# A fused adapted FFN on one core: weight loads released by other waits, the down projection's first wait placed ahead of its whole group, and the last adapter steps in another order

## The chip, the core and the metric

The kernel runs on one NeuronCore of a Trainium2 chip. It uses five engines: TensorE (PE, matrix multiplies; its weight loads are listed as PEld), VectorE (DVE), ScalarE (ACT), GpSimd (POOL) and SyncE (SP, which here only issues DMAs), and 16 DMA engines. The metric is the device time of one execution in microseconds (us). The kernel before took 229.84 us (median of 3 runs, 229.73 to 230.02).

## What is computed

The input is x, 8 batches of 128 tokens of width 512, in float32. Every batch has an index that picks one of 16 low-rank adapters (rank 16). The reference, cut:

```python
def lora_add(base, inp, A, B):
    Ab = A[layer_idx][lora_indices]
    Bb = B[layer_idx][lora_indices]
    t = jnp.einsum('bri,bni->bnr', Ab, inp)
    return base + jnp.einsum('bor,bnr->bno', Bb, t) * SCALE
gate = lora_add(jnp.einsum('bnh,fh->bnf', x, W_gate), x, A_gate, B_gate)
up = lora_add(jnp.einsum('bnh,fh->bnf', x, W_up), x, A_up, B_up)
act = jax.nn.silu(gate) * up
down = lora_add(jnp.einsum('bnf,hf->bnh', act, W_down), act, A_down, B_down)
...
w = dequantize_int4(weight_q, scale, zero_point, GROUP_SIZE)
return x + jnp.einsum('bsi,oi->bso', down, w) + bias
```

H is 512, F is 1376, and SCALE is 0.5.

## The kernel before

**Numbers.** Every float32 operand is split into a high part (a cast on ACT, names ending in `_hi`) and a low part (a subtraction on DVE, `_lo`), and each product is three matrix products: high by high, high by low, low by high. So nearly every tile that lands from a DMA passes through ACT, then DVE, then PE.

**Tiles and stages.** F is cut into 11 tiles of 128 rows (`FT`); tile 1 is short (96 rows), and its spare rows carry the adapter projections. The 1024 tokens are two halves, h = 0 and 1, so there are 22 units (`UNITS`). Tiles 0 to 3 are computed plainly (`weights`, `adapters`, line 946 and those after it). Tiles 4 to 10 (`sum_tile`, lines 1027 to 1071) use a scheme with seven products of half size, with sums of weight quarters and of inputs made beforehand. Then comes the down projection: for each of four output tiles t and each half h, `down_main(t, h)` runs 29 matmuls and `down_tail(t, h)` adds the down adapter's product and one last matmul (lines 1076 to 1114). Last, eight token tiles are multiplied by the dequantized second weight (line 1120), added to x and bias, and stored.

**Order.** All engines run instruction lists written out by hand and meet at semaphores. Nothing is scheduled by a program. What an engine does is therefore in the order of its block, and a wait holds everything behind it on that engine.

**SP** issues most loads in order: x, the weights W1, W2, W3 (`load_w`, each with a wait), then the sum tiles' weights (`load_sum_w`), the down weights (`load_wd`), the short tile's down rows `w_tail` four times into `wl_raw` (one copy for each pair of batches), then the second weight `wq`, its zero points and scales `zs`, and the bias.

**POOL** issues the indirect gathers (line 352): the adapter matrices for gate and up in three groups (early, mid, late), `ad_raw` for the down adapter's A, and at the end four gathers of 32 rows of `b_dn` into the last 32 partitions of `wl_raw`. After that it dequantizes the second weight (`wq_val`, lines 378 to 384), which waits for `wl_loed`, and adds the bias to x.

**In a sum tile** the ACT does, among other things, `sums` (the high parts of the next tile's weight sums), `silu_sum` and `third_sum`. `third_sum` copies a partial sum out of PSUM and posts `c3_copied`; PE waits for that (line 1063) after four small matmuls of `project_act`.

**The end of the sum tiles.** Each sum tile posts `p3_done` after its last product (line 1071). `project_act` (lines 970 and 972) accumulates the down adapter's first product into `td_ps` along the way. Its last two units stand inside `down_main(0, 0)` and post `td_done`. From there a chain runs before PE may do `down_tail`: ACT copies `td_ps` out (`td_copy`, lines 569 and 570), DVE adds and masks (`td_mask`, lines 836 and 841), ACT casts (`td_part`, line 575), DVE takes the low part (`td_part`, line 847, which posts `td_loed`), once for each half. `wl_raw` is split too: ACT line 585 (`wl_hi`), DVE line 858 (`wl_lo`, which posts `wl_loed`). `down_tail(0, h)` waits for `wl_loed` and `td_loed` of its half.

**Memory.** All buffers have fixed places in one arena. The place of `wl_raw` is shared with one slot of the sum tiles' weights, which is free when tile 9 has finished.

Of the kernel before, what the change touches and what calls it, by code (L numbers as in the profile page):

```python
# [5 lines left out]
F32 = mybir.dt.float32  # L6
F32R = mybir.dt.float32r
# [5 lines left out]
P = 128  # L13
# [5 lines left out]
PAIRS = NB // 2  # L19
KT = H // P  # L20
FT = -(-F // P)
FM = FT - 1
# [14 lines left out]
def adaln_ffn(nc, x, x_t, idx, w_gu, w_sum, a_gu, b_early, b_mid, b_late, a_dn, b_dn, w_dn, w_tail, wq, zs, bias, out):  # L37
# [3 lines left out]
    with ExitStack() as ctx:  # L41
# [82 lines left out]
        wd_hi = [at(f"wd_hi{n}", p, [P, FM, P], F32R, part) for n, p in enumerate(slots)]  # L124
        zs_in = [at("zs_in0", "xraw", [P, 2, H], F32, 2 * part), at("zs_in1", "weights", [P, 2, H], F32, 2 * part + 2 * row)]
        bias_t = at("bias_t", "xraw", [P, H], F32, 2 * part + row)
        wl_raw = at("wl_raw", "weights", [P, PAIRS, H], F32, 2 * part)
        wl_lo = at("wl_lo", "weights", [P, PAIRS, H], F32R, 2 * part)
        wl_hi = at("wl_hi", "weights", [P, PAIRS, H], F32R, 6 * row)
# [134 lines left out]
        def _(sp):  # L264
# [21 lines left out]
            load_w(1)  # L286
            sp.wait_ge(a_landed, 16)
            load_w(2)
            sp.wait_ge(w_loed, w_count(0))
            sp.wait_ge(b_landed[1], PAIRS * 16)  # L290
            load_w(3)
            sp.wait_ge(sh_loed, 2)
            sp.wait_ge(ad_landed, NB * 16)
            load_sum_w(4)
# [6 lines left out]
            sp.wait_ge(p3_done, SUM_TILES - 1)  # L301
            load_wd(0)
            for p in range(PAIRS):
                sp.dma_start(wl_raw[0:TAIL, p, :], w_tail).then_inc(wl_landed, 16)
            sp.wait_ge(p3_done, SUM_TILES)
            load_wd(1)

            def load_zs(k):
# [5 lines left out]
            load_zs(1)  # L314
            sp.dma_start(bias_t[:, :], bias.rearrange("(a n) -> a n", a=1).broadcast_to([P, H])
                         ).then_inc(bias_landed, 16)
            sp.wait_ge(down_done, 2)
# [17 lines left out]
        def _(pool):  # L335
# [32 lines left out]
            for p in range(PAIRS):  # L368
                gather(b_raw[0:KL, p, MID:FT, :].rearrange("p j m -> p (j m)"), b_late, rows[0:KL, p:p + 1],
                       b_landed[2])  # L370
            pool.wait_ge(p3_done, SUM_TILES - 1)
            for p in range(PAIRS):
# [19 lines left out]
        def _(act):  # L392
# [148 lines left out]
            for j in range(SUMS, FT):  # L541
                if j > SUMS:
                    silu_sum(j - 1, 1)
                first_sum(j)
                if j + 1 < FT:
                    quarters(j + 1)
                if j > SUMS:
                    act_sum(j - 1, 1)
                second_sum(j)
                if j + 2 < FT:  # L550
                    b_part(j + 2)
                if j + 1 < FT:
                    sums(j + 1)
                if j > SUMS:
                    silu_sum(j, 0)
                third_sum(j)
                if j == SUMS:
                    silu_sum(j, 0)
                if j == FM:
                    wd_part(0)  # L560
                act_sum(j, 0)
# [20 lines left out]
            act.wait_ge(bd_landed, PAIRS * 16)  # L582
            act.wait_ge(p3_done, SUM_TILES)
            for h in range(2):
                nc.scalar.copy(wl_hi[:, 2 * h:2 * h + 2, :], wl_raw[:, 2 * h:2 * h + 2, :]).then_inc(wl_hied, 1)
            for h in range(2):
                td_copy(h)
                td_part(h)
            wd_part(1)
# [14 lines left out]
        def _(dve):  # L604
# [139 lines left out]
            up_part(1)  # L744
            t_part(1)
            b_part(2)
            act_part(0)
            act_part(1)

            for u in range(2, PLAIN):  # L750
# [13 lines left out]
                if u == 3:  # L764
                    for h in range(2):
                        dve.wait_ge(ad_hied, h + 1)
                        nc.vector.tensor_tensor(ad_st[:, h, :, 1, :, :], of_half(ad_raw, h),
                                                ad_st[:, h, :, 0, :, :].bitcast(F32), SUB).then_inc(ad_loed, 1)
                if u == 4:
                    dve.wait_ge(xs_made, 2)  # L770
                    nc.vector.tensor_tensor(b22, b22, b11, SUB).then_inc(xs_made, 1)
                if u == 5:
# [82 lines left out]

            for h in range(2):
                dve.wait_ge(wl_hied, h + 1)
                nc.vector.tensor_tensor(wl_lo[:, 2 * h:2 * h + 2, :], wl_raw[:, 2 * h:2 * h + 2, :],
                                        wl_hi[:, 2 * h:2 * h + 2, :].bitcast(F32), SUB).then_inc(wl_loed, 1)
            for h in range(2):  # L860
                td_mask(h)
                td_part(h)
            wd_part(1)
# [22 lines left out]
        def _(pe):  # L886
# [189 lines left out]
            def down_main(t, h, between=()):  # L1076
# [4 lines left out]
                for n, (w, v) in enumerate(((wd_hi, act_hi), (wd_hi, act_lo), (wd_lo, act_hi))):  # L1081
                    if n == 2:
                        pe.wait_ge(wd_loed, t + 1)
                    for i in range(FM - (n == 2)):
                        if (t, h, i) == (0, 0, FM - 1):
                            pe.wait_ge((act_hied, act_loed)[n], UNITS - 1)
                        mm(ps[:, :], w[s][:, i, :], toks(v, LONG[i], h), start=n + i == 0, stop=False)  # L1087
                    if n == 1:
                        for u in between:
                            project_act(u)  # L1090

            def down_tail(t, h):
# [8 lines left out]
                last.then_inc(down_done, 1)  # L1101

            down_main(0, 0, between=(UNITS - 2, UNITS - 1))
            down_main(0, 1)
# [89 lines left out]
```

## Time and profile before

| what | value |
|---|---|
| time, median of 3 runs | 229.84 us |
| the profiled execution: time | 229.73 us |
| its span, first to last instruction | 228.0 us |
| PE busy | 222.9 us, 98% of the span |
| DVE, ACT, POOL busy | 141.8, 101.8, 56.4 us |
| granted TensorE clock, mean | 1.000 |
| moved by DMA | 24.91 MB |

The busy time of an engine is the time in which at least one of its instructions ran. A row of the timeline gives the start, the length (of the whole group, where several like instructions follow one another), the engine, the line, the operation, the tiles that are written and read, the count, and in brackets the idle time ahead of it with what ended it. Matmuls overlap in the pipeline, so the step from one start to the next is what a matmul costs, not its printed length.

### The profile page before, as it was taken

How to read it: one execution, taken by the hardware profiler on the slowest of the kernel's cores; microseconds unless marked ns; L12 is line 12 of the kernel's file. 1: busy time of each engine (PE TensorE's matmuls, PEld its weight loads, DVE VectorE, ACT ScalarE, POOL GpSimd, SP SyncE). 2: the span in 40 equal slices, each digit the busy share in tenths (PEclk: the TensorE clock that was granted, in tenths of full speed). 3: DMA queues.
4: the chain of work that ended last, by engine and by line, in shares of the span. 5: the costliest groups of instructions: out<-in, count | busy, mean ns of one | idle time of the engine just before them, and what ended most of it. 6: DMA issues, size and time to landing. Idle time of an engine off the chain costs nothing.

```text
span 228.0 us, 2906 instructions
## 1 busy us (share of the span) xinstructions
PE 222.9 (98%) x1102; PEld 188.6 (83%) x1102; DVE 141.8 (62%) x202; ACT 101.8 (45%) x153; POOL 56.4 (25%) x54
## 2 busy tenths in 40 slices
PE   8999999999999999999999999997999999999995
PEld 7889988888878888888888888886888888888884
DVE  3977779999896969696966727778411701112222
ACT  5861976876455656564646334635211601110000
POOL 3387778000000000000000230059290004920000
PEclk9999999999999999999999999999999999999999
DMA  6978628930002020202000181761803007401222
GB/s 199 401 234 244 209 84 257 252 121 0 0 3 92 0 95 0 92 0 92 3 1 0 44 255 30 271 233 14 287 0 115 0 0 222 151 0 72 110 97 92
DMA packets 9278, 24.91 MB, mean 109 GB/s; under 512 B 1392, under 2 KB 2288, under 8 KB 9136
## 3 DMA queue, kind: packets, MB, share of 16 engines
q1 hardware_dynamic: 7216, 18.62, 24.4%
q0 software_dynamic: 1616, 5.83, 8.8%
q10 hardware_dynamic: 432, 0.27, 0.4%
q8 instruction: 9, 0.15, 0.3%
q14 instruction: 5, 0.04, 0.1%
HBM read 22.62 MB, written 2.10 MB: 108 GB/s over the span
## 4 chain that ended last, share of the span: by engine, by line
PE 93%; DVE 3%; ACT 2%; issue 0%
PE gate_ps L1015 16%; PE up_ps L1015 13%; PE up_ps L1087 11%; PE gate_ps L1087 9%; PE gate_ps L946 4%; PE up_ps L946 4%; PE up_ps L1120 4%; PE gate_ps L1120 3%; PE td_ps L931 3%; PE td_ps L1120 2%; PE td_ps L972 2%; PE td_ps L970 2%; PE gate_ps L1023 2%; PE td_ps L979 2%; PE up_ps L1023 2%; DVE td_a L841 2%
## 5 line engine op out<-in xcount | busy, mean ns | idle before, releaser
L352 POOL DMA_INDIRECT wl_raw<-in_b_dn,rows x4 | 3.9, 966 | 89.9 <-PE up_ps L1023 89.0
L647 DVE SCALAR_TENSOR_TENSOR b_stack<-b_hi,lo_rows,b_raw 96x1024 fp32r<-96x1024 f32 x11 | 14.0, 1276 | 2.8 <-ACT b_hi L425 2.8
L853 DVE TENSOR_TENSOR dt_lo<-gate_ps,dt_hi 128x512 fp32r<-128x512 f32 x4 | 2.7, 687 | 20.0 <-ACT dt_hi L579 20.0
L389 POOL TENSOR_TENSOR res<-res,bias_t 128x512 f32<-128x512 f32 x8 | 10.0, 1294 | 20.2 <-DMA res<-in_x 20.2
L425 ACT CAST b_hi<-b_raw 96x1024 fp32r<-96x1024 f32 x11 | 11.5, 1047 | 6.2 <-DMA b_raw<-in_b_early,rows 4.8
L539 ACT CAST act_hi<-silu 128x512 fp32r<-128x512 f32 x7 | 4.3, 620 | 19.8 <-DVE silu L800 19.8
L579 ACT CAST dt_hi<-gate_ps 128x512 fp32r<-128x512 f32 x4 | 2.3, 587 | 22.1 <-PE gate_ps L1100 22.1
L694 DVE TENSOR_TENSOR wd_lo<-wd_raw,wd_hi 128x1280 fp32r<-128x1280 f32 x4 | 6.9, 1734 | 7.1 <-ACT wd_hi L459 7.1
L1087 PE MATMUL up_ps<-act_hi,wd_hi 128*128 128x512 f32 x40 | 9.8, 391 | 0.0
L1087 PE MATMUL gate_ps<-act_hi,wd_hi 128*128 128x512 f32 x40 | 9.8, 390 | 0.0
L1087 PE MATMUL up_ps<-act_lo,wd_hi 128*128 128x512 f32 x40 | 9.7, 389 | 0.0
L1087 PE MATMUL gate_ps<-act_lo,wd_hi 128*128 128x512 f32 x40 | 9.7, 389 | 0.0
L352 POOL DMA_INDIRECT ad_raw<-in_a_dn,ids x8 | 8.5, 1060 | 2.4 <-issue 2.4
L1087 PE MATMUL gate_ps<-act_hi,wd_lo 128*128 128x512 f32 x36 | 8.8, 389 | 0.0
L1087 PE MATMUL up_ps<-act_hi,wd_lo 128*128 128x512 f32 x36 | 8.8, 389 | 0.0
L1087 PEld LDWEIGHTS gate_ps<-act_lo,wd_hi 128*128 128x128 f32 x40 | 7.5, 188 | 1.6
L1087 PEld LDWEIGHTS up_ps<-act_lo,wd_hi 128*128 128x128 f32 x40 | 7.5, 188 | 1.6
L1087 PEld LDWEIGHTS gate_ps<-act_hi,wd_hi 128*128 128x128 f32 x40 | 7.5, 188 | 1.5
L624 DVE TENSOR_TENSOR q_lo<-q_raw,q_hi 128x768 fp32r<-128x768 f32 x7 | 6.7, 956 | 3.3 <-ACT q_hi L409 3.3
L972 PE MATMUL td_ps<-act_lo,ad_st 128*128 128x512 f32 (+1 forms) x22 | 8.7, 395 | 0.0
L1087 PEld LDWEIGHTS up_ps<-act_hi,wd_hi 128*128 128x128 f32 x40 | 7.5, 188 | 1.5
L970 PE MATMUL td_ps<-act_hi,ad_st 128*128 128x512 f32 (+1 forms) x22 | 8.6, 393 | 0.0
(255 smaller groups left out, 639.5 us busy)
## 6 DMA issues: line engine op xcount, KB each, us to landing
q_raw<-in_w_sum SPq DMA_DIRECT2D x7, 512.0 KB, 3.4
wd_raw<-in_w_dn SPq DMA_DIRECT2D x4, 640.0 KB, 3.9
x_raw<-in_x_t SPq DMA_DIRECT2D x8, 256.0 KB, 4.1
zs_in<-in_zs SPq DMA_DIRECT2D x4, 512.0 KB, 6.5
res<-in_x SPq DMA_DIRECT2D x8, 256.0 KB, 4.5
out_y<-res SPq DMA_DIRECT2D x7, 256.0 KB, 2.0
w_raw<-in_w_gu SPq DMA_DIRECT2D x3, 512.0 KB, 5.6
wq_int<-in_wq SPq DMA_DIRECT2D x1, 1024.0 KB, 4.9
```

Source lines behind the costliest of these rows:

```text
L352: nc.gpsimd.indirect_dma_start(out=dst, out_offset=None, in_=table, in_offset=bass.IndirectOffsetOnAxis(ap=at_row, axis=0)).then_inc(lande ...
L389: nc.gpsimd.tensor_tensor(res[:, n, :], res[:, n, :], bias_t[:, :], ALU.add).then_inc(biased, 1)
L425: nc.scalar.copy(b_hi[0:KL], b_raw[0:KL, :, j, :]).then_inc(b_hied, 1)
L647: nc.vector.scalar_tensor_tensor(out=b_stack[0:KL, :, j, :], in0=b_hi[0:KL].bitcast(F32), scalar=lo_rows[0:KL, 0:1], in1=b_raw[0:KL, :, j, :],
L694: nc.vector.tensor_tensor(wd_lo[s][:, :, :], wd_raw[s][:, :, :], wd_hi[s][:, :, :].bitcast(F32), SUB).then_inc(wd_loed, 1)
L946: mm(ps[:, :], w[w_slot(j)][:, k, g, :], v[:, k, cols_of(h)], start=n + k == 0, stop=False)
L970: mm(td_ps[h][:, :], w, toks(act_hi, j, h)[0:m], start=j == 0, stop=False, skip_group_check=True)
L972: last = mm(td_ps[h][:, :], w, toks(act_lo, j, h)[0:m], start=False, stop=j == FM, skip_group_check=True)
L1015: mm_of = mm(ps[:, :], w[a][:, k, :], v[b][:, k, :], start=first and n + k == 0, stop=last and n * 2 + k == 5, skip_group_check=True)
L1023: mm_of = mm(ps[:, p * PT:(p + 1) * PT], b_stack[0:KL, 2 * h + p, j, g * P:(g + 1) * P], t, start=False, stop=False, skip_group_check=True)
L1087: mm(ps[:, :], w[s][:, i, :], toks(v, LONG[i], h), start=n + i == 0, stop=False)
L1120: last = mm(ps[:, cols], v[:, t, n * P:(n + 1) * P], w[:, t, cols], start=c == 0, stop=c == 3 * KT - 1)
```

## The change

The kernel computes the same. These things differ:

- The SP's wait ahead of W2 is for the early gathers (`b_landed[0]`) instead of the A gather (`a_landed`). The waits of W3 for the mid gathers and of the first sum weights for `ad_raw` are gone.
- `wl_raw` and `wl_lo` lie 6 KB higher, in a place that is free only when tile 10 has finished. So the four `w_tail` loads and the four `b_dn` gathers wait for `SUM_TILES` instead of `SUM_TILES - 1`. `zs_in1` moves into the room that they left.
- The bias is loaded ahead of `wq` instead of behind the first `zs` loads.
- In tile 4, `silu_sum` stands ahead of `third_sum` on ACT, as it already does in tiles 5 to 10.
- One subtraction of the input sums (`b22`, 128x1024) stands earlier on DVE, after `t_part(1)`.
- PE waits for the high and low part of unit 20 (`UNITS - 1` posts) ahead of the first matmul of `down_main(0, 0)` instead of ahead of the tenth of each group.
- ACT and DVE interleave the split of `wl_raw` with the `td` chain, half by half, with the `td` steps first.

```diff
-        zs_in = [at("zs_in0", "xraw", [P, 2, H], F32, 2 * part), at("zs_in1", "weights", [P, 2, H], F32, 2 * part + 2 * row)]
+        zs_in = [at(f"zs_in{n}", p, [P, 2, H], F32, 2 * part) for n, p in enumerate(("xraw", "weights"))]
...
-        wl_raw = at("wl_raw", "weights", [P, PAIRS, H], F32, 2 * part)
-        wl_lo = at("wl_lo", "weights", [P, PAIRS, H], F32R, 2 * part)
+        wl_raw = at("wl_raw", "weights", [P, PAIRS, H], F32, 4 * row)
+        wl_lo = at("wl_lo", "weights", [P, PAIRS, H], F32R, 4 * row)
...
             load_w(1)
-            sp.wait_ge(a_landed, 16)
+            sp.wait_ge(b_landed[0], PAIRS * 16)
             load_w(2)
             sp.wait_ge(w_loed, w_count(0))
-            sp.wait_ge(b_landed[1], PAIRS * 16)
             load_w(3)
             sp.wait_ge(sh_loed, 2)
-            sp.wait_ge(ad_landed, NB * 16)
             load_sum_w(4)
...
             load_wd(0)
+            sp.wait_ge(p3_done, SUM_TILES)
             for p in range(PAIRS):
                 sp.dma_start(wl_raw[0:TAIL, p, :], w_tail).then_inc(wl_landed, 16)
-            sp.wait_ge(p3_done, SUM_TILES)
             load_wd(1)
+            sp.dma_start(bias_t[:, :], ...).then_inc(bias_landed, 16)
...
             load_zs(0)
             load_zs(1)
-            sp.dma_start(bias_t[:, :], ...).then_inc(bias_landed, 16)
...
-            pool.wait_ge(p3_done, SUM_TILES - 1)
+            pool.wait_ge(p3_done, SUM_TILES)
             for p in range(PAIRS):
                 gather(wl_raw[KL:P, p, :], b_dn, rows[0:Q, p:p + 1], bd_landed)
...
-                if j > SUMS:
-                    silu_sum(j, 0)
+                silu_sum(j, 0)
                 third_sum(j)
-                if j == SUMS:
-                    silu_sum(j, 0)
...
             act.wait_ge(wl_landed, PAIRS * 16)
             act.wait_ge(bd_landed, PAIRS * 16)
-            act.wait_ge(p3_done, SUM_TILES)
-            for h in range(2):
-                nc.scalar.copy(wl_hi[:, 2 * h:2 * h + 2, :], wl_raw[:, 2 * h:2 * h + 2, :]).then_inc(wl_hied, 1)
             for h in range(2):
                 td_copy(h)
+                nc.scalar.copy(wl_hi[:, 2 * h:2 * h + 2, :], wl_raw[:, 2 * h:2 * h + 2, :]).then_inc(wl_hied, 1)
                 td_part(h)
...
             t_part(1)
+            dve.wait_ge(xs_made, 1)
+            nc.vector.tensor_tensor(b22, b22, b11, SUB).then_inc(xs_made, 1)
             b_part(2)
...
-                if u == 4:
-                    dve.wait_ge(xs_made, 2)
-                    nc.vector.tensor_tensor(b22, b22, b11, SUB).then_inc(xs_made, 1)
...
             for h in range(2):
+                td_mask(h)
+                td_part(h)
                 dve.wait_ge(wl_hied, h + 1)
                 nc.vector.tensor_tensor(wl_lo[:, 2 * h:2 * h + 2, :], wl_raw[:, 2 * h:2 * h + 2, :],
                                         wl_hi[:, 2 * h:2 * h + 2, :].bitcast(F32), SUB).then_inc(wl_loed, 1)
-            for h in range(2):
-                td_mask(h)
-                td_part(h)
             wd_part(1)
...
                     for i in range(FM - (n == 2)):
-                        if (t, h, i) == (0, 0, FM - 1):
-                            pe.wait_ge((act_hied, act_loed)[n], UNITS - 1)
                         mm(ps[:, :], w[s][:, i, :], toks(v, LONG[i], h), start=n + i == 0, stop=False)
...
+            pe.wait_ge(act_hied, UNITS - 1)
+            pe.wait_ge(act_loed, UNITS - 1)
             down_main(0, 0, between=(UNITS - 2, UNITS - 1))
```

Three places of the engines' lists, before and in the change (line numbers are those of each kernel; the change's are up to 13 lower). A row is one instruction, or `xN` like ones, with the semaphores that it waits for.

PE, from the last product of tile 10 into `down_main(0, 0)`. `wd_hi` and `wd_lo` are the down weights' parts, `act_hi` and `act_lo` the activations'. Before:

```order
L1023 MATMUL gate_ps<-t_stack,b_stack 128x256 x2
L1087 MATMUL up_ps<-act_hi,wd_hi_102 128x512 [waits wd_hied]
L1087 MATMUL up_ps<-act_hi,wd_hi_102 128x512 x8
L1087 MATMUL up_ps<-act_hi,wd_hi_102 128x512 [waits act_hied]
L1087 MATMUL up_ps<-act_lo,wd_hi_102 128x512 x9
L1087 MATMUL up_ps<-act_lo,wd_hi_102 128x512 [waits act_loed]
L970 MATMUL td_ps<-act_hi,ad_st 128x512 [waits act_hied,ad_loed]
```

In the change:

```order
L1014 MATMUL gate_ps<-t_stack,b_stack 128x256 x2
L1076 MATMUL up_ps<-act_hi,wd_hi_102 128x512 [waits wd_hied,act_loed,act_hied]
L1076 MATMUL up_ps<-act_hi,wd_hi_102 128x512 x9
L1076 MATMUL up_ps<-act_lo,wd_hi_102 128x512 x10
L961 MATMUL td_ps<-act_hi,ad_st 128x512 [waits act_hied,ad_loed]
```

The wait for `act_loed` moved from the twentieth matmul of the group to the first.

ACT, after its last activation of the sum tiles. Before:

```order
L539 CAST act_hi<-actf 128x2x256 [waits act_done]
L585 CAST wl_hi<-wl_raw 128x1024 [waits p3_done,bd_landed,wl_landed]
L585 CAST wl_hi<-wl_raw 128x1024
L569 COPY td_a_111<-td_ps 32x256 [waits td_done]
...
L575 CAST act_hi<-td_a_111 32x2x256 [waits td_masked]
L569 COPY td_a_112<-td_ps 32x256 [waits td_done]
...
L575 CAST act_hi<-td_a_112 32x2x256 [waits td_masked]
```

In the change:

```order
L537 CAST act_hi<-actf 128x2x256 [waits act_done]
L564 COPY td_a_111<-td_ps 32x256 [waits td_done,bd_landed,wl_landed]
...
L580 CAST wl_hi<-wl_raw 128x1024
L570 CAST act_hi<-td_a_111 32x2x256 [waits td_masked]
L564 COPY td_a_112<-td_ps 32x256 [waits td_done]
...
L580 CAST wl_hi<-wl_raw 128x1024
L570 CAST act_hi<-td_a_112 32x2x256 [waits td_masked]
```

The waits for the two kinds of `wl_raw` transfers now stand ahead of the first `td` copy, and one cast of `wl_raw` stands in each half.

ACT in tile 4. Before:

```order
L425 CAST b_hi<-b_raw 96x4x256 [waits b_stacked,b_late_landed]
L413 CAST s_hi_84<-q_raw_90 128x1024 [waits s_made]
L530 COPY actf<-gate_ps 128x512 [waits act_loed,p7_done]
L535 ACTIVATE silu<-silu 128x512 [waits g1_made]
L539 CAST act_hi<-silu 128x2x256 [waits act_done]
```

In the change:

```order
L423 CAST b_hi<-b_raw 96x4x256 [waits b_stacked,b_late_landed]
L411 CAST s_hi_84<-q_raw_90 128x1024 [waits s_made]
L533 ACTIVATE silu<-silu 128x512 [waits g1_made]
L528 COPY actf<-gate_ps 128x512 [waits act_loed,p7_done]
L537 CAST act_hi<-silu 128x2x256 [waits act_done]
```

The silu moved ahead of the copy that posts `c3_copied`.

## Rows read from the trace of the kernel before

**Rows 1.** The page, part 1: busy us, share of the span, instructions.

```profile
PE 222.9 (98%) x1102; PEld 188.6 (83%) x1102; DVE 141.8 (62%) x202; ACT 101.8 (45%) x153; POOL 56.4 (25%) x54
```

**Rows 2.** Waits of PE: who waited for whom, us in total, times, longest.

```profile
PE gate_ps L1098 <- DVE act_lo L847: 1.3, 1, 1.3
```

**Rows 3.** Timeline of PE, tile 9's end to the second `down_tail`.

```profile
128.48 0.40 PE L1023 MATMUL up_ps<-t_stack,b_stack 96*128 96x256 f32 x2
...
140.25 0.40 PE L1023 MATMUL gate_ps<-t_stack,b_stack 96*128 96x256 f32 x2
140.49 2.46 PE L1087 MATMUL up_ps<-act_hi,wd_hi 128*128 128x512 f32 x10
...
155.29 0.39 PE L1100 MATMUL up_ps<-act_hi,wd_lo 128*128 128x512 f32 x1
156.99 0.36 PE L1098 MATMUL gate_ps<-act_hi,wl_hi 128*128 128x256 f32 x1 [1.31 <-DVE act_lo L847]
```

**Rows 4.** Timeline of DVE, same stretch.

```profile
141.30 0.68 DVE L808 TENSOR_TENSOR act_lo<-silu,act_hi 128x512 fp32r<-128x512 f32 x1
...
144.42 2.36 DVE L858 TENSOR_TENSOR wl_lo<-wl_raw,wl_hi 128x1024 fp32r<-128x1024 f32 x2 [0.26 <-ACT wl_hi L585]
147.23 0.69 DVE L836 TENSOR_TENSOR td_a<-td_a,td_b 32x512 f32<-32x512 f32 x1 [0.45 <-ACT td_b L570]
...
149.39 0.94 DVE L847 TENSOR_TENSOR act_lo<-td_a,act_hi 32x512 fp32r<-32x512 f32 x1 [0.68 <-ACT act_hi L575]
...
151.63 2.83 DVE L841 TENSOR_TENSOR td_a<-td_a,mask_t 32x256 f32<-32x256 f32 x2
155.15 1.70 DVE L847 TENSOR_TENSOR act_lo<-td_a,act_hi 32x512 fp32r<-32x512 f32 x1 [0.68 <-ACT act_hi L575]
```

**Rows 5.** Timeline of ACT, same stretch.

```profile
145.71 0.36 ACT L569 COPY td_a<-td_ps 32x256 f32<-32x256 f32 x1 [0.37 <-PE td_ps L972]
...
148.74 0.62 ACT L575 CAST act_hi<-td_a 32x512 fp32r<-32x512 f32 x1 [1.55 <-DVE td_a L841]
```

**Rows 6.** Timeline of POOL: first and last of four gathers, then the dequantization.

```profile
129.16 0.86 POOL L352 DMA_INDIRECT wl_raw<-in_b_dn,rows  x1 [88.96 <-PE up_ps L1023]
...
132.67 1.26 POOL L352 DMA_INDIRECT wl_raw<-in_b_dn,rows  x1 [0.30 <-issue]
...
151.24 1.51 POOL L381 TENSOR_TENSOR wq_val<-wq_val,zs_in 128x512 f32<-128x512 f32 x1 [1.45 <-DMA zs_in<-in_zs]
```

**Rows 7.** DMA issues: count, KB each, median us from issue to landing.

```profile
w_raw<-in_w_gu SPq DMA_DIRECT2D x3, 512.0 KB, 5.6
...
ad_raw<-in_a_dn,ids POOLq DMA_INDIRECT x8, 2.9
...
wl_raw<-in_b_dn,rows POOLq DMA_INDIRECT x4, 4.8
...
a_nat<-in_a_gu,rows POOLq DMA_INDIRECT x1, 6.6
```

**Rows 8.** Timeline of ACT in tile 4.

```profile
65.62 0.57 ACT L530 COPY actf<-gate_ps 128x512 f32<-128x512 f32 x1
66.10 0.63 ACT L535 ACTIVATE silu<-silu 128x512 f32<-128x512 f32 x1
```

**Rows 9.** Timeline of PE in tile 4, at the wait for the copy.

```profile
66.25 0.73 PE L1015 MATMUL gate_ps<-xt_hi,q_hi 128*128 128x512 f32 x2
```

**Rows 10.** Timeline of ACT, the early gathers and W2.

```profile
20.41 1.05 ACT L425 CAST b_hi<-b_raw 96x1024 fp32r<-96x1024 f32 x1 [4.79 <-DMA b_raw<-in_b_early,rows]
...
26.05 1.05 ACT L401 CAST w_hi<-w_raw 128x1024 fp32r<-128x1024 f32 x1
```

**Rows 11.** Timeline of PE, the first use of W2.

```profile
29.85 1.09 PE L946 MATMUL gate_ps<-xt_hi,w_hi 128*128 128x512 f32 x4
```

**Rows 12.** Timeline of DVE, new and old place of the `b22` subtraction.

```profile
34.42 1.28 DVE L647 SCALAR_TENSOR_TENSOR b_stack<-b_hi,lo_rows,b_raw 96x1024 fp32r<-96x1024 f32 x1 [1.46 <-ACT b_hi L425]
...
45.67 1.22 DVE L771 TENSOR_TENSOR x_raw<-x_raw 128x1024 f32<-128x1024 f32 x1
```

More of the change, by code:

```diff
@@ L302, in _ @@
             load_wd(0)
+            sp.wait_ge(p3_done, SUM_TILES)
             for p in range(PAIRS):
                 sp.dma_start(wl_raw[0:TAIL, p, :], w_tail).then_inc(wl_landed, 16)
-            sp.wait_ge(p3_done, SUM_TILES)
             load_wd(1)
+            sp.dma_start(bias_t[:, :], bias.rearrange("(a n) -> a n", a=1).broadcast_to([P, H])
+                         ).then_inc(bias_landed, 16)
             def load_zs(k):
@@ L314, in _ @@
             load_zs(1)
-            sp.dma_start(bias_t[:, :], bias.rearrange("(a n) -> a n", a=1).broadcast_to([P, H])
-                         ).then_inc(bias_landed, 16)
             sp.wait_ge(down_done, 2)
```

## The prediction, made before the changed kernel was run

> **What bounds the kernel now.** I read the page's busy times first: PE is busy in 98% of the span [rows 1], so every other engine matters only where PE waits for it. The list of PE's waits comes next. After the start it holds a single entry, 1.3 us at the second `down_tail`, released by the DVE's last `td_loed` [rows 2]. (A 1.1 us wait at the very start is not touched by the change.) So the change has little to win: an edit gains only if it shortens that wait or the small one in tile 4 (below), and loses wherever it makes a new one, because PE has no idle time later in which to make it up. The timelines of PE, DVE, ACT and POOL around that wait come last [rows 3 to 6]. PE starts the down projection at 140.49; the last matmul of `down_tail(0, 0)` starts at 155.29, and the next starts at 156.99. A pass of 512 columns costs 0.24 (the two half passes from 140.25 to 140.49), so PE could have gone on at 155.53: the wait costs 1.46 [rows 3]. The chain that ends it is slow in its second half: two masking products of half 1 take 2.83, and the following low part 1.70, where half 0 shows 0.94 for it [rows 4]. POOL's dequantization runs just then, from 151.24 [rows 6].
>
> The sum is made against the profiled execution, 229.73 us (span 228.0 and 1.73 around it). That is 0.11 below the median of 229.84, which I add at the end. About 0.2%, 0.46 us, is what a measurement of this kernel can tell from no change.
>
> **The change part by part.**
>
> *Term 1, PE's first wait.* The low part of unit 20 is now wanted ahead of the first down matmul. DVE computes it from 141.30, for 0.68, so until 141.98 [rows 4]. It can't come sooner, as it stands behind a sum on DVE that needs tile 10's last product, just as PE's start does. From the end of a DVE instruction that PE waits for to PE's next matmul the trace shows 156.99 less (155.15 + 1.70), 0.14 [rows 3, 4]. So PE starts at 142.12 instead of 140.49: 1.63 late. Queued behind this wait on PE are all 58 matmuls of the two main groups and the last two `project_act` units, which post `td_done`. In the kernel before, the first ten matmuls and the ten after them hid this latency. The cover is given away for nothing on this path.
>
> *Term 2, the second `down_tail`.* The `wl_raw` transfers wait for tile 10 instead of tile 9, that is 140.25 - 128.48 = 11.77 later [rows 3]. The last of the four gathers was issued at 132.67, so it goes out at 144.44 [rows 6]. The median from issue to landing of these gathers is 4.8 [rows 7]. Before, the last landed at about 137.5, and the DVE's split of `wl_raw` began at 144.42 [rows 4], so they had time to spare; now the last lands at 149.24 and runs against the chain. The lower bound for this step is 2.9 (the `ad_raw` gathers), the upper one 6.6 (the gather of `a_nat`) [rows 7]. I take 4.8, since these are the same four gathers beside the same four `w_tail` loads. More is queued on SP now (the second down weights, the bias, `wq`, `zs`), so I lean to later rather than earlier.
>
> Rule against row: four gathers of 32 rows, 64 KB each, land 4.8 after their issue here [rows 7]. The Trainium skill, page "DMA: Bandwidth & Descriptors", section "Anatomy of one DMA — SWDGE (gpsimd) path", gives a fitted time of about 2.0 us plus the bytes at 436 KB per us, which I work out as an estimate of 2.15 us; by it the landing would be at 146.6, and term 2 would be that of the first rival below. The trace disagrees, as its gathers take twice that beside other loads.
>
> ACT now waits for both transfers *ahead of* the first `td` copy; nothing else is queued there, but the whole chain is. `td_done` itself would allow the copy at 145.71 + 1.63 = 147.34 [rows 5], so the landing decides: T = 149.24. From T the new order runs: copies and mask of half 0 until the cast at T + 3.03 (145.71 to 148.74) [rows 5]; its low part starts 0.65 later (148.74 to 149.39) [rows 4, 5] and takes 0.69, the time of another 32x512 DVE instruction with POOL quiet [rows 4]; then `wl_lo` of half 0, 1.18 (2.36 for two) [rows 4]. That is T + 5.55. The cast of `wl_raw` and the copies of half 1 fit on ACT beside this. The mask of half 1 takes 1.51 (147.23 to 148.74) [rows 4, 5], then again 0.65, 0.69 and 1.18, and 0.14 to PE: T + 9.72, or 158.96.
>
> PE alone would be ready at 155.53 + 1.63 = 157.16. It waits 1.8 there, and goes on at 158.96 instead of 156.99: **+1.97**. Terms 1 and 2 don't add, as the later of the two counts. If the landing takes 2.9, PE's own 157.16 counts: +0.17. If it takes 6.6, +3.8. The POOL's share of the old wait does go: POOL now waits for the last `wl_lo`, so it can't run beside the chain. It starts its dequantization some 8 us later, which meets no one: PE first uses the result at the token tiles, behind three more output tiles, each two groups of the kind that takes 7.5 us here (140.49 to 155.53 for two and a tail). The second output tile's weights are split right behind `wl_lo`, and their low part is wanted only after 20 matmuls, 4.6 us, so that stays hidden.
>
> *Term 3, tile 4.* PE waits for the copy of `third_sum`: it ends at 65.62 + 0.57 = 66.19, and PE's matmul starts at 66.25 [rows 8, 9]. The copy starts as soon as ACT is free, so a silu put ahead of it moves it by the silu's time. That is 0.48 by the step from one to the next and 0.63 by its printed length [rows 8]; I take 0.55. Lower bound 0: tiles 5 to 10 already have this order, and the list of waits shows no PE wait in them [rows 2]. There the copy comes late for other reasons, so I take the upper side. Nothing later gives this time back, as term 2 runs from PE's own last product. **+0.55**.
>
> *At nothing.* The `b22` subtraction (1.22 where it stood) fits the 1.46 that DVE idles ahead of the third `b_stack` [rows 12]; without that cover it would delay a `b_stack` that PE wants soon after. W2 now leaves when the early gathers have landed, before 20.41 [rows 10]. At the median of 5.6 for such loads [rows 7] it lands before 26.0, and ACT wants it at 26.05 [rows 10]. PE wants the cast at 29.85, and the cast takes 1.05, so there are some 2.7 to spare on PE's direct path [rows 10, 11]. W3 and the first sum weights leave earlier than before and only gain. The bias is first used after the down projection, so its place in the queue costs nothing, except as one more load beside the gathers.
>
> **Sum.** 1.97 + 0.55 = 2.5 on 229.73 gives 232.2; with the 0.11 to the median, **232.3 us**.
>
> **The rivals.**
>
> *The gathers land promptly (not slower).* With no more than 2.9 us to landing, at 147.34, the chain ends before PE is ready, and the new wait at the start (1.63) merely replaces the old one (1.46). For: the gathers no longer sit behind a 640 KB weight load that was issued ahead of them. Against: the 4.8 of the same gathers. It gives 229.84 + 0.17 = 230.0 with term 3 at its lower bound, which is within 0.2%, and 230.5 to 230.6 with term 3. It decides from a landing of about 147.4 on, and counts as not slower while term 3 stays under 0.3.
>
> *The gathers starve.* They share the DMA engines with 768 KB of `w_tail`, 640 KB of down weights, the bias and 2 MB behind. A landing of 6.6 or more, as the `a_nat` gather shows, makes term 2 +3.8 and the time 234.2 or more. For: the much longer queue. Against: these gathers' own row.
>
> *W2 comes late.* If its load takes over 6.5 us beside the mid gathers, everything behind its cast on ACT shifts, and PE waits for `b_stack` or for W2 itself. That adds 0.5 to 2 to the forecast: 232.8 to 234.3. For: it leaves later than now, and into busy queues. Against: the spare time above.
>
> **How the numbers follow.** My forecast, a landing between 3.8 and 5.8 us, covers 231.3 to 233.4: chance 0.66. Prompt gathers 0.14 (230.0 to 230.6, and up to 231.3 with a landing between 2.9 and 3.8), starved gathers 0.10, late W2 0.06, anything else 0.04. The range 230.4 to 234.0 takes in the forecast, most of the prompt case and the milder half of the two late ones. Not slower needs the prompt case with term 3 near its lower bound, or something else: same 0.06, faster 0.03, slower 0.91.
>
> **What would show it.** Term 1: PE's first down matmul starts 1.6 after tile 10's last product, with a wait on the DVE's low part of unit 20. Term 2: ACT's first `td` copy is released by a DMA into `wl_raw`, not by PE; POOL starts dequantizing only after the second `wl_lo`; PE waits some 1.8 at the second `down_tail`. Term 3: a PE wait of some 0.6 in tile 4, released by the ACT's copy. The forecast is wrong if the copy is released by `td_done`, or if PE waits anywhere ahead of tile 4.

## The result, and the profile of the changed kernel

The changed kernel takes **238.2 us** (median of 4 runs, 237.23 to 239.51) where the kernel before, run beside it, takes 229.93 (229.73 to 230.24). The ratio is 1.0362, with an interval of 1.0304 to 1.042. It is slower by some 8.3 us; the prediction said 2.5. The profiled execution took 239.49 (span 237.7), 9.76 more than that of the kernel before, so it lies 1.3 above the median; one term below (W2) belongs to it.

The page, PE's busy share and the granted clock in 40 slices (9 is 90% or more; [rows 1] is the first row before):

```profile
PE 226.0 (95%) x1102; PEld 190.0 (80%) x1102; DVE 138.2 (58%) x202; ACT 101.8 (43%) x153; POOL 57.3 (24%) x54
...
PEclk9999999999999999999999999996799999999999
```

PE does the same 1102 matmuls, yet is busy 3.1 us longer, and the clock row has a dip which the kernel before doesn't have (its mean is 1.000). The list of PE's waits, which had one entry behind the start [rows 2]:

```profile
PE gate_ps L1087 <- DVE wl_lo L852: 2.9, 1, 2.9
PE up_ps L1087 <- DVE wl_lo L852: 1.7, 1, 1.7
PE up_ps L1076 <- issue: 1.4, 1, 1.4
PE td_ps L970 <- DVE zeros L690: 1.1, 1, 1.1
PE gate_ps L937 <- DVE actf L675: 0.9, 1, 0.9
PE gate_ps L1006 <- ACT actf L528: 0.5, 1, 0.5
PE gate_ps L946 <- DVE b_stack L640: 0.5, 1, 0.5
```

Where PE falls behind is read by holding its timeline against that of the kernel before. Five rows of before that [rows 3] and [rows 9] don't have:

```profile
57.86 0.62 PE L1015 MATMUL gate_ps<-xt_hi,q_hi 128*128 128x512 f32 x2
...
154.57 0.28 PE L1098 MATMUL up_ps<-act_hi,wl_hi 128*128 128x256 f32 x1
...
158.01 2.45 PE L1087 MATMUL up_ps<-act_hi,wd_hi 128*128 128x512 f32 x10
160.30 2.43 PE L1087 MATMUL up_ps<-act_lo,wd_hi 128*128 128x512 f32 x10
...
164.61 0.28 PE L1098 MATMUL up_ps<-act_hi,wl_hi 128*128 128x256 f32 x1
```

And of the changed kernel:

```profile
59.52 0.62 PE L1006 MATMUL gate_ps<-xt_hi,q_hi 128*128 128x512 f32 x2
...
68.42 0.73 PE L1006 MATMUL gate_ps<-xt_hi,q_hi 128*128 128x512 f32 x2 [0.48 <-ACT actf L528]
...
142.38 0.40 PE L1014 MATMUL gate_ps<-t_stack,b_stack 96*128 96x256 f32 x2
144.21 2.55 PE L1076 MATMUL up_ps<-act_hi,wd_hi 128*128 128x512 f32 x10 [1.43 <-issue]
...
156.34 2.20 PE L1076 MATMUL gate_ps<-act_hi,wd_lo 128*128 128x512 f32 x9
160.20 0.38 PE L1087 MATMUL up_ps<-act_hi,wl_hi 128*128 128x256 f32 x1 [1.66 <-DVE wl_lo L852]
...
164.34 0.58 PE L1087 MATMUL gate_ps<-act_hi,wl_hi 128*128 128x256 f32 x1 [2.93 <-DVE wl_lo L852]
...
166.21 3.96 PE L1076 MATMUL up_ps<-act_hi,wd_hi 128*128 128x512 f32 x10
170.01 2.45 PE L1076 MATMUL up_ps<-act_lo,wd_hi 128*128 128x512 f32 x10
...
174.34 0.28 PE L1087 MATMUL up_ps<-act_hi,wl_hi 128*128 128x256 f32 x1
```

| stretch, up to | before | changed | later by | added here |
|---|---|---|---|---|
| tile 4 | 57.86 | 59.52 | 1.66 | 1.66 (W2) |
| the wait for the copy in tile 4 | 66.25 | 68.42 | 2.17 | 0.51 |
| tile 10's last product | 140.25 | 142.38 | 2.13 | -0.04 |
| first down matmul | 140.49 | 144.21 | 3.72 | 1.59 |
| first `down_tail` | 154.57 | 160.20 | 5.63 | 1.91 |
| second `down_tail` | 156.99 | 164.34 | 7.35 | 1.72 |
| the next main group | 158.01 | 166.21 | 8.20 | 0.85 |
| its second ten matmuls | 160.30 | 170.01 | 9.71 | 1.51 |
| third `down_tail` | 164.61 | 174.34 | 9.73 | 0.02 |

The wait ahead of the first down matmul is listed without a releaser (`issue`). DVE's low part of unit 20 ends at 144.11, 0.10 ahead of PE's start at 144.21:

```profile
143.43 0.68 DVE L800 TENSOR_TENSOR act_lo<-silu,act_hi 128x512 fp32r<-128x512 f32 x1
```

The two tails add 3.6. The two rows behind them add 2.4 with no wait at all: the same matmuls take longer. The windows of that stretch show it (busy time of PE, PEld, DVE, ACT, POOL, then the granted clock, DMA share, GB/s):

```profile
157.00:160.00 3.00, 1.54 (x7) 0.94 (x5) 2.29 (x4) 2.45 (x7) 0.00 (x0) 1.00 0.07 27
160.00:163.00 3.00, 1.21 (x7) 0.89 (x7) 2.25 (x5) 2.03 (x3) 0.00 (x0) 0.94 0.00 0
163.00:166.00 3.00, 1.66 (x7) 1.66 (x8) 2.97 (x4) 1.17 (x2) 1.65 (x1) 0.50 0.00 0
166.00:170.00 4.00, 4.00 (x11) 3.11 (x11) 0.98 (x2) 0.59 (x1) 3.75 (x5) 0.57 0.59 172
170.00:175.00 5.00, 5.00 (x26) 4.23 (x25) 1.75 (x1) 1.27 (x1) 4.84 (x4) 1.00 0.60 194
```

PE works for less than half of 157 to 163, and then the clock is at 0.50, that is 1.2 GHz, until about 170. The ten matmuls that take 2.45 elsewhere take 3.96.

What the tails wait for begins at the gathers. ACT, the cast of W2 and the first `td` copy (before: [rows 10], [rows 5]):

```profile
28.34 1.05 ACT L399 CAST w_hi<-w_raw 128x1024 fp32r<-128x1024 f32 x1 [2.31 <-DMA w_raw<-in_w_gu]
...
154.52 0.36 ACT L564 COPY td_a<-td_ps 32x256 f32<-32x256 f32 x1 [8.93 <-DMA wl_raw<-in_b_dn,rows]
```

POOL, the last gather and the start of the dequantization [rows 6]:

```profile
146.55 0.86 POOL L350 DMA_INDIRECT wl_raw<-in_b_dn,rows  x1 [0.30 <-issue]
164.35 1.81 POOL L376 CAST wq_val<-wq_int 128x512 f32<-128x512 int32 x1 [16.93 <-DVE wl_lo L852]
```

The DMA queues from 142 to 154 (packets, MB, share of the 16 engines; q1 is SP's, q0 the gathers'), and the issues in it (count, KB each, median us to landing; [rows 7]):

```profile
q1 hardware_dynamic: 893, 2.76, 69.2%
q0 software_dynamic: 128, 0.26, 8.4%
...
wq_int<-in_wq SPq DMA_DIRECT2D x1, 1024.0 KB, 10.0
zs_in<-in_zs SPq DMA_DIRECT2D x2, 512.0 KB, 10.8
wl_raw<-in_w_tail SPq DMA_DIRECT2D x4, 192.0 KB, 3.3
wd_raw<-in_w_dn SPq DMA_DIRECT2D x1, 640.0 KB, 7.1
bias_t<-in_bias SPq DMA_DIRECT2D x1, 256.0 KB, 8.6
wl_raw<-in_b_dn,rows POOLq DMA_INDIRECT x4, 6.5
```

The last gather is issued at 146.55 and ACT goes on at 154.52: 7.97 from the issue until the data is used (the trace has the landing itself 7.9 after the issue). One by one, the four gathers took 3.9, 6.0, 7.1 and 7.9 to land, where those of the kernel before took 4.8, 5.0, 4.9 and 4.2: here each waits longer than the one ahead of it. From 154.52 the chain runs as worked out: its last `wl_lo` lets PE go at 164.34, 9.82 later (9.72 foretold). DVE's half 1 runs undisturbed, the two masks 0.76 together where [rows 4] has 2.83, the low part 0.69 where it has 1.70:

```profile
160.90 0.76 DVE L833 TENSOR_TENSOR td_a<-td_a,mask_t 32x256 f32<-32x256 f32 x2
162.34 0.69 DVE L839 TENSOR_TENSOR act_lo<-td_a,act_hi 32x512 fp32r<-32x512 f32 x1 [0.68 <-ACT act_hi L570]
```

### The profile page after: what moved, and what is told of

It is laid out like the page before. It is cut to its first block, busy times and chain, and to the rows that moved or that the text cites. A ratio compares the mean times of both kernels' runs of the same rounds, so it can differ in the third digit from the quotient of the medians.

```text
span 237.7 us, 2905 instructions
## 1 busy us (share of the span) xinstructions
PE 226.0 (95%) x1102; PEld 190.0 (80%) x1102; DVE 138.2 (58%) x202; ACT 101.8 (43%) x153; POOL 57.3 (24%) x54
## 4 chain that ended last, share of the span: by engine, by line
PE 70%; DMA 11%; DVE 7%; ACT 4%; POOL 3%; issue 2%; SPq 2%; ACTq 0%; DVEq 0%
PE gate_ps L1006 13%; PE up_ps L1006 12%; PE up_ps L1076 9%; PE gate_ps L1076 8%; PE up_ps L1111 4%; DMA w_raw<-in_w_gu 3%; DMA wl_raw<-in_b_dn,rows 3%; PE gate_ps L937 3%; PE up_ps L937 3%; PE gate_ps L1111 3%; PE td_ps L1111 2%; DMA x_raw<-in_x_t 2%; POOL b_raw L350 2%; PE gate_ps L1014 2%; PE td_ps L963 2%
## 5 line engine op out<-in xcount | busy, mean ns | idle before, releaser
L1076 PE MATMUL up_ps<-act_hi,wd_hi 128*128 128x512 f32 x40 | 11.4, 438 | 1.4 <-issue 1.4
L1076 PEld LDWEIGHTS up_ps<-act_hi,wd_hi 128*128 128x128 f32 x40 | 8.7, 219 | 3.5 <-issue 1.6
L687 DVE TENSOR_TENSOR wd_lo<-wd_raw,wd_hi 128x1280 fp32r<-128x1280 f32 x4 | 6.2, 1554 | 8.0 <-ACT wd_hi L457 8.0
L350 POOL DMA_INDIRECT ad_raw<-in_a_dn,ids x8 | 9.2, 1156 | 2.4 <-issue 2.4
L376 POOL CAST wq_val<-wq_int 128x512 f32<-128x512 int32 x4 | 4.9, 1224 | 16.9 <-DVE wl_lo L852 16.9
```

Of the source, the lines that this page charges most:

```text
L350: nc.gpsimd.indirect_dma_start(out=dst, out_offset=None, in_=table, in_offset=bass.IndirectOffsetOnAxis(ap=at_row, axis=0)).then_inc(lande ...
L376: nc.gpsimd.tensor_copy(wq_val[:, k, :], wq_int[:, k, :]).then_inc(wq_floated, 1)
L687: nc.vector.tensor_tensor(wd_lo[s][:, :, :], wd_raw[s][:, :, :], wd_hi[s][:, :, :].bitcast(F32), SUB).then_inc(wd_loed, 1)
```

## The experiments

Twelve kernels in three batches; the kernel before, run beside each, took 229.98, 230.28 and 229.70. Ratios are to it.

**The parts one by one, on the kernel before.** First, PE's wait alone:

```diff
-                        if (t, h, i) == (0, 0, FM - 1):
-                            pe.wait_ge((act_hied, act_loed)[n], UNITS - 1)
...
+            pe.wait_ge(act_hied, UNITS - 1)
+            pe.wait_ge(act_loed, UNITS - 1)
             down_main(0, 0, between=(UNITS - 2, UNITS - 1))
```

> The kernel before with one edit: PE waits for unit 20's high and low part ahead of the first down matmul. Theory (each wait of the change is paid in full, since PE has no idle time to absorb it): PE starts the down projection 1.6 us late, the last project_act units and td_done come 1.6 us late with it, and so the chain to the second down_tail ends 1.5 to 1.6 us later: about 231.4 us. Rival (the wait only takes the place of the 1.46 us wait at the second down_tail): 229.9 to 230.1 us.

231.85 us, ratio 1.0078 [1.0051, 1.0105]: 1.2 to 2.4 us more. PE waits 1.43 ahead of the down projection. The old wait at the second `down_tail` is still there, 0.43 in its trace, which is the shortest of its five executions. The medians fit a price of about 1.63, as the chain behind `td_done` moves with PE. The trace shows less: counted from tile 10's last product, PE is 1.59 later than in the kernel before at the first down matmul, but only 0.79 later at the second `down_tail`, as the masks of half 1 take 2.15 and the low part 1.02 there, where [rows 4] has 2.83 and 1.70. So in this execution the new wait takes the place of about half of the old one; for the four longer ones there is no trace.

The late place and waits of `wl_raw` alone (`wl_lo` and `zs_in1` move with it), with the old order on ACT and DVE:

```diff
...
-        wl_raw = at("wl_raw", "weights", [P, PAIRS, H], F32, 2 * part)
+        wl_raw = at("wl_raw", "weights", [P, PAIRS, H], F32, 4 * row)
...
             load_wd(0)
+            sp.wait_ge(p3_done, SUM_TILES)
             for p in range(PAIRS):
...
-            pool.wait_ge(p3_done, SUM_TILES - 1)
+            pool.wait_ge(p3_done, SUM_TILES)
```

> The kernel before with one edit: wl_raw at the later place, so that its w_tail loads and gathers wait for tile 10; the old order of ACT and DVE and the old PE waits. Theory (the gathers starve beside what SP queues behind them): the last gather is issued at 144.4 and lands some 7.9 us later, ACT splits wl_raw for 2 us first and copies td only then, POOL again runs beside the chain, and PE waits some 8 us in one piece and goes on at half clock for a while: 239 to 241 us. Rival (4.8 us to landing, as in the kernel before): PE waits some 5 us, 235 us.

240.4, ratio 1.0426 [1.0394, 1.0457]: more than the whole change costs (1.0362 [1.0304, 1.042], and 1.0343 [1.0295, 1.0392] when it was run again). Its last gather is issued at 144.38 and lands at 151.58, 7.2 later. PE:

```profile
161.57 0.55 PE L1098 MATMUL up_ps<-act_hi,wl_hi 128*128 128x256 f32 x1 [6.91 <-DVE act_lo L847]
...
165.71 0.55 PE L1098 MATMUL gate_ps<-act_hi,wl_hi 128*128 128x256 f32 x1 [2.09 <-DVE act_lo L847]
...
167.55 3.88 PE L1087 MATMUL up_ps<-act_hi,wd_hi 128*128 128x512 f32 x10
```

The second tail comes 14.1 after the landing, against 9.8 with the new order, so the interleaving gives back a part of what the late gathers take. The half clock is here too.

The early loads alone (the three waits on SP), and the silu of tile 4 alone:

```diff
-            sp.wait_ge(a_landed, 16)
+            sp.wait_ge(b_landed[0], PAIRS * 16)
             load_w(2)
...
-            sp.wait_ge(b_landed[1], PAIRS * 16)
...
-            sp.wait_ge(ad_landed, NB * 16)
```

> The kernel before with one edit: the waits of SP ahead of W2, W3 and the first sum weights as in the change. Theory (W2 leaves at 20.3 us and lands 8 us later beside the mid gathers, so PE waits for unit 2's weights and again for the third b_stack): 1.4 to 1.9 us more than before, 231.3 to 231.8 us, with both waits in PE's list. Rival (the late W2 of the changed kernel's profile was one slow execution): 229.9 us and no wait.

229.77, ratio 0.9994 [0.9972, 1.0015]: nothing, as the rival had it. W2's cast starts at 25.45, with no wait of PE behind it.

```diff
-                if j > SUMS:
-                    silu_sum(j, 0)
+                silu_sum(j, 0)
                 third_sum(j)
-                if j == SUMS:
-                    silu_sum(j, 0)
```

> The kernel before with one edit: silu_sum ahead of third_sum in tile 4. Theory: PE waits about 0.5 us more for the copy in tile 4 and nothing gives it back: 230.4 us. Rival (hidden, as in tiles 5 to 10): 229.9 us.

230.39, ratio 1.0024 [0.9999, 1.005], so 0.0 to 1.1 us; the trace settles the size, as PE's list has a new wait of 0.5 in tile 4, released by the ACT's copy.

**The interleaving alone, on the kernel before.**

```diff
             for h in range(2):
+                td_copy(h)
                 nc.scalar.copy(wl_hi[:, 2 * h:2 * h + 2, :], wl_raw[:, 2 * h:2 * h + 2, :]).then_inc(wl_hied, 1)
-            for h in range(2):
-                td_copy(h)
                 td_part(h)
...
             for h in range(2):
+                td_mask(h)
+                td_part(h)
                 dve.wait_ge(wl_hied, h + 1)
...
-            for h in range(2):
-                td_mask(h)
-                td_part(h)
```

> The kernel before, with one part of the change alone: ACT and DVE take the split of wl_raw half by half between the steps of the td chain, instead of ahead of it. The transfers into wl_raw keep their early place, the order on PE stays. Theory: the chain then starts from td_done (145.71 in the trace of before) and ends 9.72 later, at 155.43, since POOL can no longer begin its dequantization beside the chain; PE is ready at 155.53, so its 1.3 to 1.5 us wait goes: about 228.4 us, and no PE wait at the second down_tail. Rival: the chain is as long as before, because the split of the first half now stands inside it (1.18 on DVE), or POOL's share was not the reason of the slow masks: the wait of 1.3 stays and the time is 229.9.

**228.22**, ratio 0.9925 [0.99, 0.9951]: faster than both kernels. The wait at the second `down_tail` is gone from PE's list. (The profiled execution is the longest of the seven, 229.33, with a wait of 1.3 for ACT's `t_stack` early in the kernel.)

**Is it the order, or POOL?** The kernel before, its order kept, with POOL held until the chain is over:

```diff
             pool.wait_ge(wl_loed, 2)
+            pool.wait_ge(td_loed, 2)
```

> The kernel before, with one wait more: POOL begins its dequantization only when the second low part of the td chain is done. The order on ACT and DVE stays as in the kernel before. Theory (the wait of 1.46 before the second down_tail is POOL's share alone): the two masks of half 1 take 1.51 instead of 2.83 and the low part 0.69 instead of 1.70, so the chain ends 2.3 earlier, the PE wait goes, and the time is that of the interleaved order, 228.2 to 228.6. Rival (it is the order of ACT and DVE that makes the difference): the wait of 1.3 stays, 230.

228.62, ratio 0.995 [0.9931, 0.9969]. PE's wait is gone here too, with ACT and DVE in the old order. DVE, half 1, which [rows 4] shows at 2.83 and 1.70:

```profile
152.16 0.76 DVE L842 TENSOR_TENSOR td_a<-td_a,mask_t 32x256 f32<-32x256 f32 x2
153.61 0.69 DVE L848 TENSOR_TENSOR act_lo<-td_a,act_hi 32x512 fp32r<-32x512 f32 x1 [0.68 <-ACT act_hi L576]
```

So the old wait was POOL's work beside the DVE's, and both versions win by keeping them apart. The Trainium skill, page "SBUF — State Buffer", section "SBUF: two separate sides", says that a DVE operation with two SBUF inputs and a GpSimd operation that reads SBUF share a port pair under an exclusive lock. The masks, with two such inputs, agree: 2.83 for two beside POOL, 0.76 without.

**What delays the gathers.** The changed kernel with only the late `wl_raw` undone (place and waits as before):

```diff
...
             load_wd(0)
-            sp.wait_ge(p3_done, SUM_TILES)
             for p in range(PAIRS):
                 sp.dma_start(wl_raw[0:TAIL, p, :], w_tail).then_inc(wl_landed, 16)
+            sp.wait_ge(p3_done, SUM_TILES)
             load_wd(1)
...
-            pool.wait_ge(p3_done, SUM_TILES)
+            pool.wait_ge(p3_done, SUM_TILES - 1)
```

> The changed kernel with one part undone: the transfers into wl_raw go back to their early place (w_tail behind the first down weights, gathers after tile 9, their own place in memory). All else of the change stays. Theory (nearly the whole loss hangs on the late gathers): the chain starts from td_done, 1.63 later than before, and ends at about the time PE is ready, so no PE wait at the down_tails, no fall of the clock, and what is left is the first wait (1.63 in place of 1.46), the silu (0.55) and whatever the early loads cost in this run (0 to 1.9): 230.5 to 232.5. Rival (the loss is spread over the other edits, or the clock falls whatever the gathers do): 235 or more.

230.9, ratio 1.0056 [1.0033, 1.008]. In its trace, the shortest of the ten executions, PE's list has no wait at the tails, the clock is 1.00, and the tail matmuls follow within 0.1. From 1.0362 to 1.0056 is 3.1%, 7.0 us of the 8.3.

Then the late place kept, but SP's later loads held:

```diff
                 sp.dma_start(wl_raw[0:TAIL, p, :], w_tail).then_inc(wl_landed, 16)
+            sp.wait_ge(bd_landed, PAIRS * 16)
             load_wd(1)
```

> The changed kernel, but SP issues the second down weights, the bias, wq and zs only once the gathers into wl_raw have landed. Theory (the loads behind starve the gathers): the last gather lands 3 to 5 us after its issue instead of 7.9, the two PE waits at the first down_tails shrink from 2.9 and 1.7 to under 1.5 together, the granted clock doesn't fall to 0.5 behind them, and the time is 231.5 to 233.5. Rival (the gathers are slow whatever SP does: they are held up by w_tail, which still goes out ahead of them, or by their own queue): landing 7 or more, waits and time as in the changed kernel, 237.5 to 239.

230.86, ratio 1.0047 [1.0013, 1.008]: as good as the early place, and better than the 231.5 to 233.5 that was expected. POOL's last gather, what SP did once it had landed, and ACT's first copy, which is now released by PE:

```profile
145.25 0.86 POOL L351 DMA_INDIRECT wl_raw<-in_b_dn,rows  x1 [0.30 <-issue]
```

```profile
147.98 0.35 SPq L278 DMA_DIRECT2D wd_raw<-in_w_dn  x1
```

```profile
148.28 0.36 ACT L565 COPY td_a<-td_ps 32x256 f32<-32x256 f32 x1 [3.99 <-PE td_ps L964]
```

The last gather lands at most 2.7 after its issue. Holding only `wq` and `zs` (2 MB) the same way, with the down weights and the bias (0.9 MB) let through:

```diff
+            sp.wait_ge(bd_landed, PAIRS * 16)
             sp.wait_ge(act_loed, UNITS)
             sp.dma_start(wq_int[:, :, :], wq).then_inc(wq_landed, 16)
```

> The changed kernel, but only wq and zs (2 MB) wait until the gathers into wl_raw have landed; the second down weights and the bias (0.9 MB) go out as in the changed kernel, in the middle of the gathers. Theory A (the 2 MB issued beside the last gather starve it): last landing 3 to 5 us after its issue as when all four were held, no PE waits over 0.5 at the down_tails, 230.5 to 231.5. Theory B (any queue of weights beside the gathers is enough): last landing 6 us or more, PE waits of over 2 us together and half clock behind them, 235 to 238.

234.84, ratio 1.0218 [1.0184, 1.0251]. The last gather, issued at 146.85, lands at 153.1 (SP issues `wq` at 153.13): 6.3. PE waits 2.93 at the second tail, and the ten matmuls behind it take 4.04. This profile is that of the longest of the five executions (237.39), in which W2 was late as well; only its landings and waits are read here, not its time. In these traces the last gather lands the later the more is queued beside it: 2.7 with `w_tail` alone, 6.3 with 0.9 MB more, and 7.1 to 7.97 in the five profiles with another 2 MB. Theory B holds in the landing, the wait and the clock; the median is just below its 235, so the 2 MB have a share too. Whether the amount alone decides, or also what is issued ahead of what, was not tried: in the kernel before 640 KB went out just ahead of `w_tail`, and the last gather took 4.2.

**The clock.** The changed kernel, with products on PE that are overwritten later, in place of waiting:

```diff
+            pe.wait_ge(act_done, UNITS)
+            for n, h in ((11, 0), (6, 1)):
+                for _ in range(n):
+                    mm(down_ps[1][0][:, :], wd_hi[0][:, 0, :], toks(act_hi, LONG[0], 0), start=True, stop=True)
+                down_tail(0, h)
-            down_tail(0, 0)
-            down_tail(0, 1)
```

> The changed kernel, with products put on PE whose result is overwritten: eleven 512-column matmuls ahead of the first down_tail (2.6 us) and six ahead of the second (1.4 us), just where PE otherwise waits 2.9 and 1.7 us for the DVE's low part of wl_raw. They fill waits and should shift nothing by themselves. Theory (PE's idle time in those waits lets its clock fall): the granted clock stays at 1.00 behind the second down_tail, the ten matmuls that took 3.96 take 2.45 again, and the time is about 2.3 us less than the changed kernel, 235.5 to 236.3. Rival (the clock falls for another reason): clock 0.50 to 0.57 there again, and 238 or, where the added products outlast the wait, more.

235.14, ratio 1.0242 [1.0192, 1.0291]. The gathers are as late as ever (7.5), but the clock stays at 1.00:

```profile
156.76 2.65 PE L1099 MATMUL up_ps<-act_hi,wd_hi 128*128 128x512 f32 x11
...
162.31 0.38 PE L1087 MATMUL gate_ps<-act_hi,wl_hi 128*128 128x256 f32 x1 [0.57 <-DVE wl_lo L852]
...
163.36 2.44 PE L1076 MATMUL up_ps<-act_hi,wd_hi 128*128 128x512 f32 x10
```

Seventeen useless matmuls make the kernel 2.4 to 3.1 us faster than without them (237.59 and 238.2). Those two ran in other batches; by the ratios to the kernel before it is 2.3 to 2.8. The clock is 1.00 in all four executions, against 0.978 to 0.991 in those of the changed kernel, so its fall comes from PE's idling. The two rows of the table price it at 2.4; in the second profile of the changed kernel they come to 2.0.

**W2.** The changed kernel with the three waits on SP as before, and the changed kernel again beside it:

```diff
-            sp.wait_ge(b_landed[0], PAIRS * 16)
+            sp.wait_ge(a_landed, 16)
             load_w(2)
...
+            sp.wait_ge(b_landed[1], PAIRS * 16)
...
+            sp.wait_ge(ad_landed, NB * 16)
```

> The changed kernel with the early loads' part undone: W2, W3 and the first sum weights wait again as in the kernel before. To be held against the changed kernel run again beside it. Theory (the 1.9 us by which PE was late at tile 4 in the profile of the changed kernel, behind W2, belong to that execution and not to the change; single runs differ by as much in when the early gathers land): no difference, 237.2 to 238.4. Rival (W2 comes late in most executions): 1.4 to 2 us less than the changed kernel, about 236.3.

> The changed kernel again, as the partner of the run with the early loads undone and of the run with wq and zs held. Every theory expects 238 us, and the PE waits of 2 to 3 us each at the first two down_tails. What is looked for besides: whether W2's cast again waits for its load (28.34 in the first profile, against 25.4 to 27.0 in the other runs that have the new early loads).

237.67 (ratio 1.0353 [1.031, 1.0396]) and 237.59 (1.0343 [1.0295, 1.0392]): no difference that can be told. In the second profile of the changed kernel the cast of W2 starts at 25.80 without a wait. Of the seven profiles with the new early loads three show ACT idle for W2 (2.31, 1.52 and 2.36 us) and four do not. It is a matter of the single execution. With the waits gone, W3 and the first sum weights leave right behind W2 (20.41, 20.78 and 21.25 in the first profile of the change). W2's load took 7.9, 8.3 and 8.3 to land in the three, and 5.4 to 7.1 in the four. What makes it late in some was not tried.

## Why the prediction was wrong

- **Term 1, right.** PE starts the down projection 1.59 later (1.63 foretold), behind a wait of 1.43. On its own this edit costs 1.2 to 2.4 by the medians' interval, in line with the term, and 0.79 in the one trace.
- **Term 2, wrong in the landing: this is the step that failed.** The term counted 4.8 us from the last gather's issue to its landing, the median of the same gathers in the kernel before; the changed kernel shows 7.97. All else of the step held: the copy released by the DMA, the issue every 1.17, the 9.72 from landing to PE (9.82), POOL out of the chain's way. With 7.97 the same working gives 144.44 + 7.97 + 9.72 = 162.13 instead of 156.99, +5.1, and with term 3 235.5 us; the run with PE kept busy, which has the late gathers without the half clock, took 235.14. The lean "to later rather than earlier" was the right direction. But the row of before was that of another queue: its gathers had no `wq` and `zs` behind them. The upper bound of 6.6, one early gather's, lies below all five last landings with the full queue (7.1 to 7.97).
- **The rival "the gathers starve", given 0.10, is what happened.** The two runs that hold SP's loads show its cause, the queue of weights issued in the midst of the gathers. Its price of 234.2 or more had the direction, and left out the clock.
- **The rule that was weighed.** The estimate from the Trainium skill, page "DMA: Bandwidth & Descriptors", section "Anatomy of one DMA — SWDGE (gpsimd) path", was 2.15 for such a gather. With SP's later loads held the last one took 2.7; beside them, 7.97. So these traces come near it only where SP's later loads are out of the way.
- **A term that was missing.** Once PE had idled 1.66 and 2.93 with 1.2 of work in between, its clock stood at half until about 170: +2.4. The prediction asked what a longer wait costs, and counted its length alone. 235.5 and 2.4 make 237.9, against medians of 238.2 and 237.59.
- **Term 3, right:** 0.51 measured, 0.55 foretold.
- **At nothing.** The place of `b22` shows no wait of its own. W2's late arrival cost 1.66 in the profiled execution, and nothing that the medians could tell. Its load was counted at 5.6, the median of such loads in the kernel before, and took 7.9: the same kind of miss as in term 2. PE waited 0.9 and 0.5 behind it, ahead of tile 4, which the prediction had named as a sign that it is wrong. W3 and the bias show no wait of PE.
- **The rival "prompt gathers"** had a price that fits: with SP held, the last gather lands in 2.7 and the kernel is 0.58 slower than the one beside it by the medians (230.86 and 230.28), 0.3 to 1.8 by the interval, where 0.7 was worked out.

## What to carry to other kernels

A landing time read in one profile belongs to what was queued beside it then. If a change moves a transfer, list what else is issued from a little before it until it lands, and hold the later loads behind it if they can wait: that one line was worth 7 us here. And a wait of some 3 us on a busy PE is to be priced twice, once for its length and once for the matmuls behind it at the lower clock; the single waits of 1.43 and 1.46 left the clock at 1.00.

Of the whole change one part is worth keeping, the interleaved order on ACT and DVE with the transfers at their early place (228.22), or the single wait on POOL that does nearly the same (228.62).

## What the runs showed of the hardware

- Four gathers of 64 KB from POOL's queue land 2.7, 6.3 or 7.1 to 7.97 us after the last is issued, as SP's queue holds 0, 0.9 or 2.9 MB more beside `w_tail`; in the slowest case they get 8.4% of the DMA engines' time and SP's loads 69.2% [the window 142 to 154 above].
- The granted clock fell to 0.50 around PE waits of 1.66 and 2.93 (1.40 and 2.93 in the second profile), in one of 6.91 (the late place alone), and behind one of 2.93 alone (the run with `wq` and `zs` held), but not behind 1.43 and 0.57 (PE kept busy) nor the 1.46 of the kernel before. It came back to 1.00 while PE worked at half speed.
